# Six of eight key chunks' normalisers through memory, and a new order of the normalising products

**Profile.** How to read it: one execution, slowest core, us unless ns; L and a number is a source line. 1 busy time by engine, 2 the same in 40 slices (tenths; PEclk the granted TensorE clock), 3 DMA queues, 4 the chain that set the end, 5 groups by cost and what they waited for, 6 DMA issues and landing times.

```text
span 443.2 us, 8811 instructions
## 1 busy us (share of the span) xinstructions
PE 416.7 (94%) x2724; PEld 332.5 (75%) x2724; DVE 330.5 (75%) x953; ACT 275.5 (62%) x554; POOL 162.8 (37%) x165
## 2 busy tenths in 40 slices
PE   7899999999999999999999989999999999999930
PEld 6777677677677677677677556599999999999920
DVE  3676988979979979979979997776674334477784
ACT  3865667667667667667667647278555655555555
POOL 3001002332331331331331320266777656555550
PEclk9999999999999999999999999999999999999985
DMA  7991520600600600600500470798888998498443
GB/s 208 281 245 46 166 72 12 190 26 14 191 24 13 191 26 12 192 24 14 168 25 13 121 249 14 236 322 295 242 272 257 303 347 248 150 382 281 138 147 107
DMA packets 44549, 69.42 MB, mean 157 GB/s; under 512 B 6791, under 2 KB 27788, under 8 KB 44376
## 3 DMA queue, kind: packets, MB, share of 16 engines
q1 hardware_dynamic: 35528, 58.26, 43.0%
q0 software_dynamic: 4544, 8.54, 5.6%
q10 hardware_dynamic: 4432, 2.07, 1.6%
HBM read 51.89 MB, written 18.40 MB: 159 GB/s over the span
## 4 chain that ended last, share of the span: by engine, by line
PE 85%; DVE 7%; ACT 2%; DMA 2%; issue 1%; ACTq 0%; POOL 0%; DVEq 0%; SPq 0%; POOLq 0%
PE psO L608 11%; PE psA L500 11%; PE psA L501 10%; PE psA L502 10%; PE psG L738 9%; PE psA L587 5%; PE psS L738 5%; PE psG L500 4%; PE psA L655 3%; PE psG L630 3%; PE psG L501 3%; PE psG L502 3%; PE psG L599 2%; PE psO L546 1%; PE psG L708 1%
## 5 line engine op out<-in xcount | busy, mean ns | idle before, releaser
L458 POOL DMA_INDIRECT expert_rows<-rows,pos x64 | 62.0, 968 | 95.0 <-PE psA L502 60.6
L483 POOL DMA_INDIRECT expert_results<-q_act,kT x56 | 55.6, 992 | 33.3 <-DVE q_act L1301 22.6
L763 ACT ACTIVATE kT<-psA,bf_col 128x512 f32<-128x512 f32 x64 | 44.0, 688 | 35.1 <-PE psA L502 34.7
L608 PE MATMUL psO<-qn,mixed 128*128 128x512 f32 x128 | 64.4, 594 | 0.0
L763 ACT ACTIVATE q_act<-psA,bf_col 128x512 f32<-128x512 f32 x64 | 44.1, 689 | 23.6 <-PE psA L502 23.1
L938 DVE TENSOR_TENSOR k_lo<-psA,k_hi 128x512 fp32r<-128x512 f32 x64 | 43.9, 687 | 16.3 <-ACT k_hi L763 15.7
L738 PE MATMUL psG<-x_raw,q_act 128*128 x384 | 46.9, 275 | 0.2
L738 PEld LDWEIGHTS psG<-x_raw,q_act 128*128 128x128 f32 x384 | 44.9, 192 | 0.6 <-issue 0.6
L587 PEld LDWEIGHTS psA<-cst,kT 128*128 128x128 f32 x256 | 31.2, 140 | 16.9 <-issue 5.6
L763 ACT ACTIVATE k_hi<-psA 128x512 fp32r<-128x512 f32 x64 | 38.1, 595 | 6.4 <-PE psA L587 6.1
L500 PE MATMUL psA<-xT_hi,wk_hi 128*128 128x512 f32 x64 | 41.2, 644 | 0.7 <-DVE wk_lo L938 0.7
(11 more groups left out here) (219 smaller groups left out, 1054.3 us busy)
## 6 DMA issues: line engine op xcount, KB each, us to landing
k_hi<-expert_weights SPq DMA_DIRECT2D x15, 578.0 KB, 5.5
k_lo<-expert_weights SPq DMA_DIRECT2D x15, 578.0 KB, 5.5
w_more<-expert_weights SPq DMA_DIRECT2D x9, 578.0 KB, 5.7
expert_weights<-w_more SPq DMA_DIRECT2D x8, 512.0 KB, 2.9
kT<-expert_rows SPq DMA_DIRECT2D x28, 132.0 KB, 4.2
bc<-normalisers SPq DMA_DIRECT2D x14, 256.0 KB, 3.9
gm<-normalisers SPq DMA_DIRECT2D x14, 256.0 KB, 4.7
w_raw<-w SPq DMA_DIRECT2D x8, 256.0 KB, 3.4
```

The lines of the kernel that those rows point to most:

```text
L458: pool.indirect_dma_start(xs, bass.IndirectOffsetOnAxis(ap=pos_2[o % 2][:, j, k:k + 1], axis=0), rows_2[o % 2][:, j, k, :], None).then_inc ...
L483: pool.indirect_dma_start(ys, bass.IndirectOffsetOnAxis(ap=xrow[r][:, c, D:D + 1].bitcast(I32), axis=0), yrow[u][:, c, :], None, bounds_ch ...
L608: mm(psO[:, :], mixed[:, c, :], qn[:, c % 4, :], start=c == 0, stop=c == CH - 1).then_inc(o_pe, 1)
L763: return act.activation(out_, in_, func, **kw)
```

**Starting point.**

- median of three runs: 445.33 us
- profiled execution, its own time: 444.96 us
- its span: 443.2 us
- TensorE matmul busy: 416.7 us (94%)
- VectorE busy: 330.5 us (75%)
- ScalarE busy: 275.5 us (62%)
- GpSimd busy: 162.8 us (37%)
- granted clock of TensorE, mean: 0.984
- spread products (36 matmuls): 15.1 us busy, 457 ns in the mean
- chain that ended last: TensorE 85%, VectorE 7%, ScalarE 2%, DMA 2%

**Task.**

```python
q, k = relu(q @ W_f + b_f), relu(k @ W_f + b_f)
kv = einsum('bhnd,bhne->bhde', k, v)
out = einsum('bhnd,bhde->bhne', q, kv)
normalizer = einsum('bhnd,bhd->bhn', q, k.sum(axis=2))
out = out / (normalizer[..., None] + 1e-06)
x = layernorm(x + (out.transpose(0, 2, 1, 3).reshape(B, N, H * D) @ W_out + b_out))
```

**Modification.**

`RELAYED` becomes a tuple, one entry for each batch: the chunks below it are spread by TensorE, the others go through memory. It is 3 after batch 0, 2 after batches 1 to 6, and 8 after batch 7. The rows go out in two halves (chunks below 4, chunks from 4), each with a semaphore of its own. The copies come back into spaces that are free by then, so that six chunks have one each. While a batch is computed, chunk c is normalised after the low part of chunk c - 1 and not before it, and the output of a chunk comes two chunks behind and not one. The last column sum of batch 7 moves behind its loop. The weight splits move: two of them in batch 2, none in batch 7. In the expert blocks the first norm and the fill of batch 7, most of the last statistics, two chains and one norm come a step or two later.

```diff
-STAT_AT = {**{28 + q: (q,) for q in range(8)}, 37: (8,), 38: (9,), 39: (10,), 40: (11, 12, 13)}
-CHAIN_AT = {36: (0, 4, 0), 37: (0, 4, 1), 40: (4, 7, None)}
-NORM_AT = {38: 0}
+STAT_AT = {28: (0,), 29: (1,), **{29 + q: (q,) for q in range(2, 9)}, 39: (9,), 40: (10, 11, 12, 13)}
+CHAIN_AT = {38: (0, 4, 0), 39: (0, 4, 1), 40: (4, 7, None)}
+NORM_AT = {39: 0}
-RELAYED = CH // 2
+RELAYED = (3, *(2 for _ in range(1, B - 1)), CH)
-SPLIT_AT = {1: ((0, 2), (1, 5)), **{b: ((b, 3),) for b in range(2, B)}}
+SPLIT_AT = {1: ((0, 2), (1, 5)), 2: ((2, 2), (3, 5)), **{b: ((b + 1, 3),) for b in range(3, B - 1)}}
...
-        copies_at = {RELAYED: bc[:, 0, :], RELAYED + 1: bc[:, 1, :], RELAYED + 2: gm[:, 0:S], RELAYED + 3: gm[:, S:]}
+        def copies_at(c, p):
+            def tokens(q):
+                return x_raw[:, q * TILES:(q + 1) * TILES, :].rearrange("p t d -> p (t d)")
+            return (xT_raw[:, max(p - 1, 0) * S:max(p, 1) * S], tokens(max(p - 1, 0)), bc[:, 0, :], bc[:, 1, :], tokens(p), gm[:, 0:S], gm[:, S:])[c - 1]
...
-                    for i in range(2):
-                        first = 2 * RELAYED + i
-                        rows_ = rn[first:first + 3 * (QUAD + 2) + 1:QUAD + 2, 1, None, :]
-                        sp.dma_start(rs[:, i], rows_.broadcast_to([CH - RELAYED, COPIES, S])).then_inc(r_out, 16)
-                    sp.wait_ge(r_out, 32 * (b + 1))
-                    for c in range(RELAYED, CH):
+                    for h in range(2):
+                        lo_ = max(RELAYED[b], h * CH // 2)
+                        for i in range(2):
+                            first = lo_ % 4 * QUAD + 2 * lo_ + i
+                            some = (h + 1) * CH // 2 - lo_
+                            rows_ = rn[first:first + (some - 1) * (QUAD + 2) + 1:QUAD + 2, 1, None, :]
+                            sp.dma_start(rs[lo_:lo_ + some, i], rows_.broadcast_to([some, COPIES, S])).then_inc(r_out[h], 16)
+                    for c in range(RELAYED[b], CH):
+                        sp.wait_ge(r_out[2 * c // CH], 32 * (b + 1))
                         if c == CH - 2:
                             sp.wait_ge(m_pe, 2 * (b + 1))
-                        sp.dma_start(copies_at[c], rs[c - RELAYED][:, :, None, :].broadcast_to([2, COPIES, DH // COPIES, S])).then_inc(bc_in[c], 16)
+                        sp.dma_start(copies_at(c, b), rs[c][:, :, None, :].broadcast_to([2, COPIES, DH // COPIES, S])).then_inc(bc_in[c], 16)
...
+                behind = 2 if cur else 1
...
-                    if prev and c + 1 < (RELAYED if cur else CH):
+                    if prev and c + 1 < RELAYED[p]:
                         spread_norm(c + 1)
...
-                    if prev and c:
-                        output(c - 1)
+                    if prev and c >= behind:
+                        output(c - behind)
                 if prev:
-                    output(CH - 1)
+                    for c in range(CH - behind, CH):
+                        output(c)
...
                 if n == 3:
-                    first_norm(B - 1)
                     exponents(B - 1)
                 if n == 4:
+                    first_norm(B - 1)
+                if n == 5:
                     fill(B - 1)
...
                 for c in range(CH):
-                    if prev:
+                    if prev and (b == B or c == 0):
                         normalise(c)
...
                     if cur and c:
                         key_lo(c - 1)
-                    if cur and c % 2 and (c < CH // 2 or b == B - 1):
+                    if cur and c % 2 and (c < CH // 2 or b == B - 1 and c < CH - 1):
                         column_sums(c // 2)
+                    if cur and prev and c:
+                        normalise(c)
...
-                if b < B - 1:
-                    for i in range(CH // 4, CH // 2):
+                if cur:
+                    for i in range(CH // 4 if b < B - 1 else CH // 2 - 1, CH // 2):
                         column_sums(i)
```

More of the change, by code:

```diff
@@ L132, in program @@
         xs = nc.dram_tensor("expert_rows", [XS_ROWS, ROW], F32, kind="Internal").ap()
-        rs = nc.dram_tensor("normalisers", [CH - RELAYED, 2, COPIES, S], F32, kind="Internal").ap()
+        rs = nc.dram_tensor("normalisers", [CH, 2, COPIES, S], F32, kind="Internal").ap()
         ys = nc.dram_tensor("expert_results", [TOPK * N, D], F32, kind="Internal").ap()
@@ L240, in program, with arrivals @@
         psY2 = [bank[:, 0:2 * D].rearrange("p (t d) -> p t d", d=D) for bank in (psG[:, 1, :], psS)]
-        copies_at = {RELAYED: bc[:, 0, :], RELAYED + 1: bc[:, 1, :], RELAYED + 2: gm[:, 0:S], RELAYED + 3: gm[:, S:]}
+        def copies_at(c, p):
+            def tokens(q):
+                return x_raw[:, q * TILES:(q + 1) * TILES, :].rearrange("p t d -> p (t d)")
+            return (xT_raw[:, max(p - 1, 0) * S:max(p, 1) * S], tokens(max(p - 1, 0)), bc[:, 0, :], bc[:, 1, :], tokens(p), gm[:, 0:S], gm[:, S:])[c - 1]
+        def arrivals(c, p):
+            return 16 * sum(c >= RELAYED[q] for q in range(p + 1))
         def bank_of(n):
@@ L278, in program @@
         in_xr0, in_fold_q, in_fold_v, tab_step = (sem(n) for n in ("in_xr0", "in_fold_q", "in_fold_v", "tab_step"))
-        r_out, bc_in = sem("r_out"), [sem(f"bc_in{c}") for c in range(CH)]
+        r_out, bc_in = [sem(f"r_out{h}") for h in range(2)], [sem(f"bc_in{c}") for c in range(CH)]
         r_h, r_l, bc_pe, in_spread, spread_ready = (sem(n) for n in ("r_h", "r_l", "bc_pe", "in_spread", "spread_ready"))
@@ L358, in _ @@
                     sp.wait_ge(n_step, N_STEPS * (b + 1))
-                    for i in range(2):
-                        first = 2 * RELAYED + i
-                        rows_ = rn[first:first + 3 * (QUAD + 2) + 1:QUAD + 2, 1, None, :]
-                        sp.dma_start(rs[:, i], rows_.broadcast_to([CH - RELAYED, COPIES, S])).then_inc(r_out, 16)
-                    sp.wait_ge(r_out, 32 * (b + 1))
-                    for c in range(RELAYED, CH):
+                    for h in range(2):
[7 more added lines that the diff above has]
+                        sp.wait_ge(r_out[2 * c // CH], 32 * (b + 1))
                         if c == CH - 2:
                             sp.wait_ge(m_pe, 2 * (b + 1))
-                        sp.dma_start(copies_at[c], rs[c - RELAYED][:, :, None, :].broadcast_to([2, COPIES, DH // COPIES, S])).then_inc(bc_in[c], 16)
+                        sp.dma_start(copies_at(c, b), rs[c][:, :, None, :].broadcast_to([2, COPIES, DH // COPIES, S])).then_inc(bc_in[c], 16)
+            sp.wait_ge(qn_done, CH * (B - 1))
             sp.wait_ge(x_l, B)
@@ L1180, in normalise @@
                 def normalise(c):
-                    relayed = cur and c >= RELAYED
+                    relayed = c >= RELAYED[p]
                     if relayed:
-                        dve.wait_ge(bc_in[c], 16 * (p + 1))
+                        dve.wait_ge(bc_in[c], arrivals(c, p))
                     else:
-                        dve.wait_ge(bc_pe, RELAYED * p + c + 1)
+                        dve.wait_ge(bc_pe, sum(RELAYED[0:p]) + c + 1)
                     if c >= 4:
                         dve.wait_ge(o_pe, CH * p + c - 3)
-                    dve.tensor_tensor(qn[:, c % 4, :], q_act[:, c, :], copies_at[c] if relayed else psG[:, c % 2, :], ALU.mult).then_inc(qn_done, 1)
+                    dve.tensor_tensor(qn[:, c % 4, :], q_act[:, c, :], copies_at(c, p) if relayed else psG[:, c % 2, :], ALU.mult).then_inc(qn_done, 1)
                 def key_lo(c):
```

**After the run.** New time over old: 1.0121, so slower.

The changed kernel takes 450.93 us (median of six runs, 449.5 to 451.64) against 445.22 us; the ratio is 1.0121 (1.0102 to 1.0141), so it is slower by 5.7 us.

A forecast was written before the change was run, and what follows sets the result against it. The prediction took TensorE to bound the eight attention batches. It summed 445.33 - 3.1 - 1.3 + 3.0 = 443.9 us, and put the likeliest time at 443.6 us as a read may land earlier, range 440.6 to 446.4.

The forecast's parts named there:

- the batches: Attention batches: 3.1 us of spread products and 1.3 us in batch 7 saved, against 3.0 us of new waiting.
- the late steps: Steps put later in the expert blocks: claimed to stay behind TensorE, and given nothing in the sum.
- 13 spread products off TensorE, 3.1 us: One product fewer after batch 0, two after each of batches 1 to 6, at 0.24 us each: 3.1 us saved.
- The wait for chunk 2's normaliser, 3.0 us: Batches 2 to 6: late read delays chunk 4's turn 0.4 us, the next chunk some 0.2 us; 3.0 us lost.
- Batch 7 was to give back 1.3 us: Batch 7: TensorE's idle 0.49 and 0.84 us, waiting for low parts of keys, mostly recovered by reordering; 1.3 us saved.
- The strongest way to the other side: Six reads in flight land chunk 2 a further 0.8 us later in five batches: 4 us, about 447.5 us.

**Why the prediction was wrong.**

I forecast 443.6 us; the kernel takes 450.9, 5.7 us more than before. The main cause is the first norm of batch 7, put one expert block later: with it and the fill put back the kernel took 447.07 us, 3.9 us less. With the later statistics and chains put back too it took 446.56 us, 0.5 us less again. The batches hold the remaining 1.4 us to the 445.12 us that the kernel before took beside these runs. So the batches, which I had at 1.4 us to the good, came out about as much to the bad, and the forecast would have been off without the late steps too.

- **The late steps were given nothing, since they were taken to lie behind TensorE. This step failed, and it is the main cause.** With the first norm and the fill alone put back the kernel took 447.07 us, 3.9 us less; with these alone moved in the kernel before it took 447.76 instead of 445.12 us, 2.6 us more. ScalarE runs the first norm where the program puts it: one block later it stands behind the switch to Exp and back to Gelu (two table loads of 1.28 us) and behind four Gelus, and ends at 303.88 us. TensorE's rank products, small products that place each token among the rows of its expert, write to the tile that the norm reads last, and the program has them wait for it. Before, they found it done; now TensorE idles 1.96 us. I had not asked which wait ends last at the rank products; that ScalarE is busy only 62% of the span does not tell. The Trainium skill, ScalarE: Activation LUTs, section What ACT_TABLE_LOAD costs, gives about 1283 ns for the load; the trace agrees with 1.28 us.
- **13 spread products off TensorE, 3.1 us: right in the work removed, wrong in what it is worth.** A product is 0.24 us, and 13 are gone. But in batches 2 to 6 the turn of chunk 3 starts 6.46 us into the half in the changed kernel and 6.45 or 6.46 us with chunk 2's product put back: VectorE's low part of chunk 1 sets it. Of the two products that a batch saves, one is worth nothing. The other is worth about 0.2 us: with it alone gone, and no read late, the low halves of batches 3 to 6 took 16.37 to 16.39 us against 16.58.
- **The wait for chunk 2's normaliser, 3.0 us: the read is late as I said, but it holds TensorE elsewhere, and that the size comes out near is in part luck.** I forecast a landing some 4.2 us after the read's issue, and idle time of TensorE ahead of the turn of chunk 4 in each of batches 2 to 6. VectorE began chunk 2's product 4.32 us after the read's issue in batch 4 and 3.34 to 3.60 us after it in the other four, and had waited for it in all five (0.33 to 1.42 us). The turn of chunk 4 was held in batch 4 alone; in the others the delay shows from chunk 5 on, or hardly. Against 16.58 - 2 x 0.24 = 16.10 us, the low halves of batches 2 to 6 hold 0.84, 0.61, 1.33, 0.36 and 0.35 us, 3.5 us in all. Some 1.1 us of that is the held turn of chunk 3, about 0.22 us in each batch, which the read does not cause; some 2.4 us are left for the read. With late steps put back and chunk 2 spread by TensorE again the kernel took 444.32 against 445.51 us of before; with late steps put back and chunk 2 through memory, 446.56 against 445.12 us. Sending chunk 2 through memory so costs 1.2 + 1.4 = 2.6 us, net of the products that it saves; in the two profiled executions the low halves of batches 1 to 6 show 1.7 us of it.
- **Batch 7 was to give back 1.3 us, and two products besides; this step failed.** Its low half takes 19.59 us against 19.57. Its waits are 0.92, 0.84 and 0.30 us, 2.06 us against 1.53 before, which is the two products over again: the timeline of VectorE shows no idle time from 244.12 to 261.75 us, and the new order only moves the wait. The last wait is for chunk 7's product, which now stands behind chunk 6's low part. Put ahead of it (late steps put back), the low half of batch 7 falls to 19.00 us, and the kernel from 446.56 to 445.93 us, though the ranges of these runs overlap.
- **The strongest way to the other side was named wrongly.** I looked for it in the six reads in flight, which were to land chunk 2 a further 0.8 us later, 447.5 us. In the profiled execution VectorE went on 3.34 to 4.32 us after the issue of chunk 2's read, in batches 2 to 6, against the 4.2 us that I had for a landing with four reads; the time went over at a step of the diff that I had priced at zero.

**What to carry to other kernels.**

A step that an engine with slack runs late is not free: ask which wait it will end, and what stands ahead of it on its own engine, table loads included. Here ScalarE was busy 62% of the span, and the price of one norm run a block later, with the fill, was 3.9 us. Taking work off the bounding engine pays only where no other engine sets its next step and what replaces it is there in time: with the late steps where they had been and chunk 3 as the first chunk through memory the kernel was 1.2 us faster than before, and with chunk 2, which is needed one chunk earlier, 1.4 us slower. And after an idle time price the clock, too: the stretch behind it ran at half rate in one of the two profiled executions that had one of about 2 us.

**What the runs showed of the hardware that was not expected.**

An idle time of TensorE of about 2 us was followed by some 3 us at a granted clock of 0.50 in one execution (1.96 us idle, next step 5.01 us) and by none in another (1.98 us, 3.46 us). The reads of chunk 2's normalisers from memory, 256 KB each and issued 4.36 us after the writes in batches 3 and 4 alike (107.31 to 111.67, 140.74 to 145.10), let VectorE go after 3.60 us in one and 4.32 us in the other; why is open. One output product of 128x512 in float32 more takes TensorE 0.87 us: from the start of the last outputs of a low half to the first query product there are 124.11 - 122.80 = 1.31 us with two outputs and 124.97 - 122.79 = 2.18 us with three.
